# A transformer layer on eight cores: the order of VectorE's additions, the rounds of row sums and the places of large transfers in the attention stage

### Which function is being tuned?

```python
q, k = rms_norm(x @ Wq.T), rms_norm(x @ Wk.T)        # per head of 128
v = x @ Wv.T
attn = softmax(q @ k.T * 128 ** -0.5)
y = attn @ v
vn = v / maximum(norm(v), 1e-12)
y = y - sum(y * vn, axis=-1) * vn
attention = y @ Wo.T
x = x + layernorm(attention_of(layernorm(x)))
x = x + layernorm(ffn(layernorm(x)))                 # gate, up, down: 5504 channels, low-rank experts
```

### Which lines change?

VectorE's twelve threes of a unit are now the unit's threes 0, 1, 4 to 8 and 11 to 15 (before 2 to 4, 6 to 8, 10 to 12 and 14 to 16). The part of a unit's end that needs the dot products becomes `project`, called after the first addition of the next unit; `inverse` and `divide` come one addition later. The row sums on TensorE come in three rounds a unit, after threes 3 and 10 and at the end, in place of four; the number of tiles in them is the same. The sixteen pieces of the output weights are requested one a unit after the second round of units 8 to 23, where they were requested one a round from the end of unit 15; the first gate weights and up weights come in units 25 and 26, and the two tiles of the residual in units 26 and 27.

```diff
         inside = list(range(xa_, (NALL * u + NALL) // 3))
-        DVE_X.append([inside[i] for i in (2, 3, 4, 6, 7, 8, 10, 11, 12, 14, 15, 16)])
+        DVE_X.append([inside[i] for i in (0, 1, 4, 5, 6, 7, 8, 11, 12, 13, 14, 15)])
         end = LAST_X[u]
-        for lo, hi in ((xa_ - 1, inside[1]), (inside[5], inside[9]), (inside[13], inside[17]), (inside[18], end)):
-            after = inside[3] if hi == inside[1] else hi
+        for lo, hi in ((xa_ - 1, inside[3]), (inside[9], inside[10]), (inside[16], end)):
             ks = [T for X in range(max(lo, 0), hi + 1) if X not in DVE_X[u] for T in tiles(X) if T // NALL == u]
-            ROUNDS[after] = (u, ks, hi == inside[1], hi == end)
+            ROUNDS[hi] = (u, ks, hi == inside[3], hi == end)
...
-            if u == 24:
-                for t in range(2):
-                    s.dma_start(out=xa2[t][:, :], in_=x_my[(T0 + t) * 128:(T0 + t + 1) * 128, :]).then_inc(xr_in[t], 16)
             s.wait_ge(dnd_out, 16 * (u + 1))
...
             s.dma_start(out=rdn_sb[:, :], in_=rdd[u % 2].broadcast_to([128, 512])).then_inc(rdn_in, 16)
+
+            if 26 <= u < 28:
+                t = u - 26
+                s.dma_start(out=xa2[t][:, :], in_=x_my[(T0 + t) * 128:(T0 + t + 1) * 128, :]).then_inc(xr_in[t], 16)
...
         for cb in range(NCB):
-            g.wait_ge(dn_done, UNIT_R[15] + cb)
+            g.wait_ge(dn_done, UNIT_R[7 + cb] + 2)
             g.dma_start(out=wo_sb[:, cb * D:(cb + 1) * D], in_=woT[cb * 128:(cb + 1) * 128, :]).then_inc(wo_in, 16)
...
-        g.wait_ge(dn_done, UNIT_R[23])
-        gate_up(0)
+        g.wait_ge(dn_done, UNIT_R[24] + 2)
+        g.dma_start(out=cat(wg_sb[0][:, :], NCB), in_=rows(wg_r[0])).then_inc(wgu_in[0], 16)
+        g.wait_ge(dn_done, UNIT_R[25] + 2)
+        g.dma_start(out=cat(wu_sb[0][:, :], NCB), in_=rows(wu_r[0])).then_inc(wgu_in[0], 16)
...
             v.tensor_tensor(yv_sb[:, :], yraw_sb[:, :], vn_of(u), ALU.mult).then_inc(yv_done, 1)
+
+        def project(u):
             v.wait_ge(dot_done, u + 1)
             v.tensor_tensor(dv_sb[:, :], dn_ps[:, :], vn_of(u), ALU.mult).then_inc(dot_read, 1)
...
-                if k == 2 and u >= 1:
+                if k == 1 and u >= 1:
+                    project(u - 1)
+                if k == 3 and u >= 1:
                     inverse(u - 1)
-                if k == 7 and u >= 1:
+                if k == 8 and u >= 1:
                     divide(u - 1)
...
         unit_end(NU - 1)
+        project(NU - 1)
         inverse(NU - 1)
```

### Where does the old version spend its time?

How to read it: one execution, slowest core, us unless ns; L and a number is a source line. 1 busy time by engine, 2 the same in 40 slices (tenths; PEclk the granted TensorE clock), 3 DMA queues, 4 the chain that set the end, 5 groups by cost and what they waited for, 6 DMA issues and landing times.

```text
span 2806.0 us, 40003 instructions; the slowest of 8 cores (2790.8 to 2806.0 us)
## 1 busy us (share of the span) xinstructions
PE 2730.9 (97%) x14010; PEld 1210.0 (43%) x14010; DVE 1372.1 (49%) x1759; ACT 1461.2 (52%) x1551; POOL 105.7 (4%) x179
## 2 busy tenths in 40 slices
PE   5899999999999999999999999999999999999998
PEld 2444455444333333333333334544444444444443
DVE  3551455553788888877888886620000000000015
ACT  3565566665999999998999994320000000000011
POOL 0000000000000000000000000000000000011100
PEclk9999999999999999999999999999999999999999
DMA  7643333331011001144011006454443433349535
GB/s 180 158 124 80 112 130 133 123 136 60 17 13 16 13 13 17 13 72 74 16 31 43 13 9 100 151 105 76 75 72 64 75 69 67 60 94 135 73 51 195
DMA packets 100193, 214.66 MB, mean 76 GB/s; under 512 B 35272, under 2 KB 64456, under 8 KB 88464
## 3 DMA queue, kind: packets, MB, share of 16 engines
q0 software_dynamic: 50272, 91.91, 20.3%
q1 hardware_dynamic: 49440, 120.14, 14.1%
q10 hardware_dynamic: 288, 0.04, 0.0%
HBM read 281.62 MB, written 22.35 MB: 108 GB/s over the span
## 4 chain that ended last, share of the span: by engine, by line
PE 87%; DVE 5%; DMA 4%; ACT 2%; issue 2%; DVEq 0%; POOL 0%; ACTq 0%; SPq 0%; POOLq 0%
PE S_ps L1128 14%; PE yT_ps L1085 13%; PE opb L1253 11%; PE gu L1224 11%; PE gu L1236 10%; PE kq_ps L1002 10%; PE v_ps L975 7%; PE cps L1192 4%; DVE pacc_sb L620 2%; PE dn_ps L1103 2%; PE tp_ps L958 2%; DMA wv_sb<-wvT 1%; PE ssq_ps L1009 1%; PE gu L1240 1%; PE t_ps L1207 1%
## 5 line engine op out<-in xcount | busy, mean ns | idle before, releaser
L872 ACT ACTIVATE P_sb<-S_ps 128x1536 bf16<-128x1536 f32 (+1 forms) x683 | 936.7, 1464 | 66.6 <-PE S_ps L1128 63.9
L620 DVE TENSOR_TENSOR pacc_sb<-P_sb,pacc_sb 128x1536 f32<-128x1536 bf16 x320 | 562.3, 1757 | 33.3 <-ACT P_sb L872 6.2
L1128 PE MATMUL S_ps<-qth,KV_sb 128*128 128x512 bf16 x2048 | 554.8, 379 | 3.2 <-DVE KV_sb L480 2.0
L1085 PE MATMUL yT_ps<-P_sb,KV_sb 128*128 128x512 bf16 x2048 | 553.9, 379 | 0.1
L929 ACT ACTIVATE hid<-gu 128x512 bf16<-128x512 f32 x86 | 51.4, 597 | 574.5 <-PE gu L1241 574.5
L715 DVE TENSOR_TENSOR hid<-hid,gu 128x512 bf16<-128x512 bf16 x86 | 59.1, 687 | 580.8 <-ACT hid L929 580.8
L1224 PE MATMUL gu<-xn2T,wg_sb 128*128 128x512 bf16 x1376 | 313.5, 381 | 4.1 <-DMA wu_sb<-wu_r 4.1
L1236 PE MATMUL gu<-xn2T,wu_sb 128*128 128x512 bf16 x1376 | 311.0, 379 | 0.0
L1085 PEld LDWEIGHTS yT_ps<-P_sb,KV_sb 128*128 128x128 bf16 x2048 | 200.0, 98 | 243.3 <-issue 1.9
L1253 PE MATMUL opb<-wdq_sb,hid 128*128 128x512 bf16 x1376 | 302.4, 379 | 0.0
L1128 PEld LDWEIGHTS S_ps<-qth,KV_sb 128*128 128x128 bf16 x2048 | 165.8, 97 | 308.2 <-issue 184.9
(11 more groups left out here) (127 smaller groups left out, 1967.7 us busy)
## 6 DMA issues: line engine op xcount, KB each, us to landing
xa<-x_my SPq DMA_DIRECT2D x70, 1024.0 KB, 5.8
wg_sb<-wg_r POOLq DMA_DIRECT2D x43, 512.0 KB, 5.2
wu_sb<-wu_r POOLq DMA_DIRECT2D x43, 512.0 KB, 7.2
wdq_sb<-wd POOLq DMA_DIRECT2D x40, 512.0 KB, 8.7
KV_sb<-wq_r POOLq DMA_DIRECT2D x16, 512.0 KB, 7.2
rdn_sb<-rdd SPq DMA_DIRECT2D x32, 256.0 KB, 4.7
wo_sb<-woT POOLq DMA_DIRECT2D x16, 512.0 KB, 6.3
out<-xa SPq DMA_DIRECT2D x8, 1024.0 KB, 5.6
```

The costliest lines, as they stand in the source:

```text
L620: v.tensor_tensor(pacc_sb[:, :], P[:, :], pacc_sb[:, :], ALU.add).then_inc(pacc_done, 1)
L872: a.activation(P_sb[X % 8][:, 0:n], S_ps[X % 2][:, 0:n], AF.Exp).then_inc(e_done, 1)
L1085: mm = te.matmul(yT_ps[:, :], KVh[:, u // (2 * NKV), NT + kt * 128:NT + (kt + 1) * 128], P_sb[X % 8][:, (T % 3) * 512:(T % 3 + 1) * 512], ...
L1128: mm = te.matmul(S_ps[i % 2][:, (T % 3) * 512:(T % 3 + 1) * 512], KVh[:, h // NKV, kt * 128:(kt + 1) * 128], qth[h % 2][:, qb * 512:(qb + ...
```

### What were the times without the change?

| What | Before |
|---|---|
| time, median of 3 runs (lowest to highest) | 2811.56 us (2807.47 to 2811.73) |
| the profiled execution: its own time | 2807.62 us |
| its span, slowest core (all cores 2790.8 to 2806.0) | 2806.0 us |
| TensorE busy | 2730.9 us, 97% |
| ScalarE busy | 1461.2 us, 52% |
| VectorE busy | 1372.1 us, 49% |
| granted TensorE clock, core means | 0.995 to 0.997 |
| chain that ended last: PE, DVE, DMA, ACT | 87%, 5%, 4%, 2% |

### What did the forecast say?

The prediction took TensorE in the attention stage as the limit; 5 to 7 us from stalls and 3 to 6 us from the dropped round, less some ScalarE starving, made about 10 to 12 us: 2800 us, range 2785 to 2817.

### What happened to the run time?

The kernel needs nearly the same time, 0.47% less.

The changed kernel takes 2798.43 us (median of 4 runs, 2795.09 to 2799.62) where the kernel before takes 2809.98 us beside it: ratio 0.9953, 95% interval 0.9936 to 0.997. The profiled execution took 2797.97 us with a span of 2796.4 us. Medians and ratios here leave out the executions in which the cores of one die ran at a lower granted clock and took longer.

A forecast was written before the change was run, and what follows sets the result against it.

The forecast's parts named there:

- TensorE is the limit, and VectorE only where its chain stretches: Attention stage: undisturbed, TensorE is busy all of 100 us, ScalarE 94, VectorE 83; VectorE comes near only at stretched dependent waits.
- The stalls are worth 5 to 7 us: Attention stage, where TensorE waits for VectorE's partial sums and weight pieces crowd one unit: estimated gain 5 to 7 us.
- the two means that the estimate named: An addition filling VectorE's wait for the dots, and output weights fetched one a unit over sixteen units instead of four.
- this slack: About 1.6 us a unit off VectorE's chain by filling the wait; claimed to pay only in units where TensorE waited.
- One weight piece a unit keeps each delay within the slack: Output weight transfers: spread over sixteen units instead of four, each delay should stay within about 1.6 us a unit.
- Three rounds in place of four are worth 3 to 6 us, as a switch of 0.1 to 0.2 us each: TensorE's row sums: one round fewer saves a switch of 0.1 to 0.2 us, tiles staying; 3 to 6 us over 32 units.
- ScalarE starves longer at the merged round, which takes some back: Merged last round of row sums: ScalarE idles longer, taking back some of the gain; no size given.
- The other side, 2820 us: Weight transfers meet returning reciprocals in sixteen units, 2.5 us each, half hidden: about 20 us more; slower had chance 0.17.

### Why was the prediction right, and where its reasons were not?

The forecast was 2800 us, some 10 to 12 us faster. The kernel became 11.5 us faster, 2809.98 to 2798.43 us, as much as the attention stage lost, whose 31 units between the first and the last copy of the row sums shrank from 971.5 to 960.0 us. **Two causes make it up: VectorE's new order, which keeps the delays of the weight transfers from reaching TensorE (7.0 us when done alone, 971.5 to 964.5 us), and the fourth round of row sums that goes (4.3 us between cores without any delay: 963.3 us with the merged round cut in two again, 959.0 us without).** The new places of the transfers add 0.4 us on top of these (960.4 to 960.0 us), too little to be told from nothing.

- *TensorE is the limit, and VectorE only where its chain stretches.* Right for the delays: before, ten units at the transfers took 314.0 to 323.5 us by core, and 309.8 to 309.9 after; in the worst 34 us TensorE's busy time rose from 31.07 to 34.00. In undisturbed units it is half of the matter. Between two rounds of row sums ScalarE goes from one exponential to the next without idle time, their starts 1.33 us apart (core 4 after), while TensorE's three scores and three products take 1.30 us where they run back to back (0.65 each). There ScalarE sets the pace, and TensorE does so around the rounds.
- *The stalls are worth 5 to 7 us.* Right in size, a little low: before, the delays cost 8.2 us (971.5 us against the 963.3 us of cores without any delay, which the changed kernel with its last round cut in two showed on six cores), and after, 1.0 us (960.0 against 959.0 on cores without delay), so 7.2 us came back. In part this was luck: of the two means that the estimate named, the filled wait gained nothing, and the spread of the transfers gained next to nothing on top of the order. The rest of VectorE's order, its new threes and later inversion, was not in the reckoning.
- *The addition of 1.8 us in the wait for the dots takes 1.6 us off VectorE's chain, and this slack pays.* This step failed as a reason for the gain. The wait for the dots did fall from 56.6 to 5.4 us, but the additions then ran ahead of ScalarE and waited 40.5 us for exponentials, 5.0 before: most of the wait was exchanged for another. With the projection put back ahead of the first addition the stage took 959.7 us with the new transfers and 960.4 with the old ones, no more than with it. The second of these had lesser delays of the stores: at three of four unit ends the sums went ahead of the weight piece.
- What takes the delays up instead is how late the sums may return before TensorE waits for VectorE's partial sums. A store that took 5.3 us beside a weight piece in place of 1.7 is as long in the new order as in the old, and VectorE still waits for the returning sums (56.6 us over the eight cores with the order alone, 72.8 before); but TensorE's waits for the partial sums fell from 54.4 us in 49 times to 8.1 in 9. Take the time from the copy of the sums to their reading, VectorE's idle time from there on, and the time that the finished partial sums lie ready: together they came to 10.7 us before and about 12.5 us with the order alone (medians of units 8 to 13, eight cores). After the change they are 12.1 us, and with the projection put back 12.1 us as well: the sums are read 0.9 us later there, and 1.0 us less is left behind the reading. That is why filling the wait gained nothing.
- This measure does not explain all. With the inversion and division one addition earlier it is 10.3 us, less than before, and yet the stage took 960.9 us, at the lesser delays of the stores and with TensorE waiting 13.4 us in 12 times over the eight cores. Which part of the order does most stays open: whether the new set of threes does it alone, with the filled wait and the later inversion both undone, was not tried.
- *One weight piece a unit keeps each delay within the slack.* Nearly true, but it was an alternative, not a part of the sum: the transfers alone brought 6.0 us, the order alone 7.0, both together with four rounds 8.0 (963.5 us). Three pieces a unit instead of four with the old order left the stage at 971.4 us. Whether one piece a unit helps by its number or by its place, away from the store of the sums, was not separated.
- *Three rounds in place of four are worth 3 to 6 us, as a switch of 0.1 to 0.2 us each.* Right in size: cutting the merged round in two again cost 0.14 us a unit. The tiles do not all stay, though. From a round's first matmul to the scores behind it, a round of six tiles took 0.54 us and the last round 0.76; the merged one takes 0.98 us in eleven of the 32 units and 1.19 in the others, so 0.32 and 0.11 us less. Eleven units save a step of 0.21 us with the switch, as the tiles go four side by side.
- *ScalarE starves longer at the merged round, which takes some back.* Right: its idle time there is 0.64 us in the median, where it was 0.41 us with the last round cut in two. TensorE's rounds became shorter by 0.18 us a unit in the mean, and 0.14 came through. That its idle time ahead of exponentials fell from 66.6 to 58.8 us in all, between the slowest cores, is mostly the delays that went: without delays it was 58.7 us with four rounds and 57.0 with three (core 4 of each).
- *The other side, 2820 us, by meetings of weight pieces with the returning reciprocals in sixteen units.* They do meet, at a lower price: with the transfers moved alone VectorE waited 46.4 us in 50 times for the reciprocals at the ends of the first 31 units over the eight cores, 0.9 us each where 2.5 was feared, and TensorE 16.8 us in 25 times for the partial sums. After the change these are 26.7 us in 30 times and 5.2 us in 6. The division comes about 19.0 us after the copy there, where it came at 17.9.

The Trainium skill ("DMA: Bandwidth & Descriptors", section "Issuing engines are not separate DMA queues") says that transfers issued from different engines run on the same 16 DMA engines and interleave. The traces agree: SyncE's 8 KB store takes 1.7 us alone and 4.7 to 6.4 us beside a weight piece that GpSimd requested, counted to the issue of the read that waits for it.

### What carries over to other kernels?

When a small transfer in a chain is delayed by a large one, ask first how late its result may come before the engine that sets the pace waits: an order that moved this from 10.7 to about 12.5 us after the copy took up as much here as moving the large transfers did (7.0 and 6.0 us), and the two did not add (8.0). Filling an engine's wait gained nothing here, as the work put there mostly brought the engine sooner to its next wait. To price a small gain in every unit, compare the cores without delays: here six such cores agree to a tenth of a microsecond and give 4.3 us to the rounds, while the interval of the whole kernel's ratio is nearly 10 us wide.

### What was not expected of the hardware?

An 8 KB store went from 1.7 to 5.3 us in the mean when a piece of 512 KB was requested with it, counted to the issue of the read that waits for it. Row sums in column groups of 32 were paid by fours here: six tiles took 0.54 us and eight 0.55, and in merged last rounds fourteen tiles took 0.65 us and sixteen 0.86, one step of 0.21 us, where one full matmul of the scores takes 0.22 (0.65 us for three). The delays differ much by core in one execution: in the unit that took 33.8 us on core 3 after, core 0 took 30.8.
